# One bank per head for both scores, replication ahead of the last exponentials, memsets and the weight mean moved

### Which function is being tuned?

```python
x = x + conv_block(layernorm(x))      # window attention, see below
x = x + ffn(layernorm(x))             # 4 experts, best 2 of them, gelu

# conv_block, 8 heads of 12 channels, 16 windows of 4x4 tokens
xc  = mean of each window;  q, k, v = xc @ qkv_w.T
attn = q @ k.T * scale;     indices = top_k(attn, 4)
xo  = softmax(attn) @ v                               # 16 coarse tokens
a2  = softmax(Q_window @ K[the 4 chosen windows].T * scale)
yo  = a2 @ V[the 4 chosen windows]                    # 256 fine tokens
z   = 0.5 * dwconv3x3(repeat(xo, 4x4), dwx_w, dwx_b) + 0.5 * yo
out = dwconv3x3(z, dw_w, dw_b) @ pw_w.T + pw_b
```

### What was edited?

Both scores of a head now use the same bank (`SCORES`), the replication a bank of its own (`REPLICA`, that of head 0). TensorE lowers the first pair ahead of the third pair's `scores_a`, and replicates between the halves of the third pair's lowering. VectorE's three memsets stand behind the maxima and the replication. The column mean of the pointwise weights goes from ScalarE to VectorE, behind the maxima; GpSimd splits the first expert's weights ahead of its work on that mean. A filler matmul of 512 columns is added behind the wait for the first rstd, and in the head VectorE's steps change order. The banks of the later stages change places.

```diff
-        SCORE_A, SCORE_B, PV = (0, 1, 4, 5, 2, 3, 6, 7), (0, 1, 4, 5, 0, 1, 2, 3), (7, 4)
-        CONV, ZMAP = (0, 1), (COARSE, 3)
-        XT2, GATE, UP = (6, 7), 0, (2, 3, 4, 5)
-        Y = [(0, 0), (1, 1), (6, 6), (7, UP[0])]
+        SCORES, REPLICA, PV = (0, 1, 4, 5, 2, 3, 6, 7), 0, (1, 4)
+        CONV, ZMAP = (6, 7), (2, 3)
+        XT2, GATE, UP = (0, 1), 6, (2, 3, 4, 5)
+        Y = [(6, 6), (7, 7), (0, 0), (1, UP[0])]
...
 # GpSimd
             nc.gpsimd.tensor_tensor(xo_diag[:, :, :], ...).then_inc(xo_done, 1)
+            pool.wait_ge(w1_in, 16)
+            split_up(0)
             pool.wait_ge(pw_mean_done, 1)
             nc.gpsimd.tensor_scalar(pw_mid[:, 0:C], pw_sb, pw_mid[:, AT_MEAN:COLS], None, ALU.subtract)
             # five tap_w products
-            for e in range(EXPERTS):
+            for e in range(1, EXPERTS):
+                split_up(e)
...
 # ScalarE
-            nc.scalar.activation(pw_part[:, :], pw_sb, ACT.Copy, scale=1.0 / C, accum_out=pw_mid[:, AT_MEAN:COLS])
             for h in range(HEADS - 2):
                 exps(h)
...
 # VectorE, head
             low_weights(1, 1)
-            low_weights(0, 2)
             dve.wait_ge(pool_psum, CHUNKS)
             nc.vector.tensor_copy(pooled[:, :], bank(POOLED)[0:C, 0:NWIN])
-            dve.wait_ge(t_split, CHUNKS)
-            nc.vector.tensor_tensor(by_chunk(t_lo), turned, by_chunk(t_hi).bitcast(F32), ALU.subtract)
+            low_weights(0, 2)
             dve.wait_ge(qc_psum, 1)
             nc.vector.tensor_tensor(qbd[0:C, :, :], ...)
+            dve.wait_ge(t_split, CHUNKS)
+            nc.vector.tensor_tensor(by_chunk(t_lo), turned, by_chunk(t_hi).bitcast(F32), ALU.subtract)
...
 # VectorE, attention
-            nc.vector.memset(z_mid[:, :, :], 0.0)
-            nc.vector.memset(z_left[:, :, :], 0.0)
-            nc.vector.memset(g_prob[:, :, :], -1.0)
-            for t in range(PAIRS):
+            maxima(0, 2)
+            for t in range(1, PAIRS):
                 maxima(2 * t, 2)
+            nc.vector.bn_stats(pw_stats[:, :], pw_sb)
+            nc.vector.bn_aggr(pw_mid[:, AT_MEAN:AT_MEAN + 2], pw_stats[:, :])
             dve.wait_ge(rep_psum, 1)
             # up_a and upb_sb, from bank(REPLICA) in place of bank(COARSE)
+            nc.vector.memset(z_mid[:, :, :], 0.0)
+            nc.vector.memset(z_left[:, :, :], 0.0)
+            nc.vector.memset(g_prob[:, :, :], -1.0)
...
 # TensorE
             pe.wait_ge(rstd_done, 1)
+            keep_warm(WARM_RSTD, WARM_FIRST)
             keep_warm(WARM_RSTD, WARM_FIRST, 2)
...
+            pe.wait_ge(neg_ready, 1)
+            pe.wait_ge(a_max, 2)
+            lower((0, 1), 0)
             pe.wait_ge(kq_ready, PAIRS)
             scores_a(2)
-            pe.wait_ge(neg_ready, 1)
-            pe.wait_ge(a_max, 2)
-            lower(0, 0)
-            scores_b(0)
+            scores_b((0, 1))
             pe.wait_ge(a_max, 4)
             lower((2, 3), 0)
             scores_a(3)
             scores_b((2, 3))
             pe.wait_ge(a_max, 6)
-            pe.wait_ge(exp_done, 2)
-            lower(2, 0)
-            scores_b(2)
-            pe.wait_ge(a_max, HEADS)
-            lower(3, 0)
-            scores_b(3)
+            lower((4, 5), 0)
             pe.wait_ge(xo_done, 1)
+            pe.wait_ge(exp_done, 1)
             # two replication matmuls, into bank(REPLICA) in place of bank(COARSE)
+            scores_b((4, 5))
+            pe.wait_ge(a_max, HEADS)
+            lower((6, 7), 0)
+            scores_b((6, 7))
             weigh(0, 0)
             weigh(0, 1)
             weigh(1, 0)
             weigh(1, 1)
```

More of the change, by code:

```diff
@@ L112, in metaformer_image @@
         w1_hi, w1_lo = [sb(f"w1_{p}", [C + 1, UNITS, P], F32R) for p in ("hi", "lo")]
-        pw_part, pw_mid = sb("pw_part", [C + 1, C]), sb("pw_mid", [C + 1, COLS])
+        pw_stats, pw_mid = sb("pw_stats", [C + 1, 6]), sb("pw_mid", [C + 1, COLS + 1])
         tap_w = sb("tap_w", [C, len(PE_TAPS), COLS])
@@ L219, in metaformer_image @@
         z_psum, z_done, z_shifted, pw_psum = [sem(n) for n in ("z_psum", "z_done", "z_shifted", "pw_psum")]
-        pw_mean_done, pw_centred, x_centred = [sem(n) for n in ("pw_mean_done", "pw_centred", "x_centred")]
+        pw_stats_done, pw_mean_done, pw_centred, x_centred = [sem(n) for n in ("pw_stats_done", "pw_mean_done", "pw_centred", "x_centred")]
         conv_step = [sem(f"conv_step_{c}") for c in range(CHUNKS)]
@@ L299, in _, with split_up @@
                                     ALU.mult).then_inc(xo_done, 1)
+            def split_up(e):
+                some = slice(HCH * e, HCH * e + HCH)
+                nc.gpsimd.tensor_copy(w1_hi[:, some, :], w1_sb[:, some, :]).then_inc(w1_split, 1)
+                pool.wait_ge(w1_split, e + 1)
+                nc.gpsimd.tensor_tensor(w1_lo[:, some, :], w1_sb[:, some, :], w1_hi[:, some, :].bitcast(F32), ALU.subtract).then_inc(w1_parts, 1)
+            pool.wait_ge(w1_in, 16)
+            split_up(0)
             pool.wait_ge(small_in, 16)
@@ L305, in _ @@
             for n, k in enumerate(PE_TAPS):
-                nc.gpsimd.tensor_scalar(tap_w[:, n, :], pw_mid[0:C, :], small_sb[0:C, S_DW + k:S_DW + k + 1], None,
+                nc.gpsimd.tensor_scalar(tap_w[:, n, :], pw_mid[0:C, 0:COLS], small_sb[0:C, S_DW + k:S_DW + k + 1], None,
                                         ALU.mult).then_inc(taps_ready, 1)
-            pool.wait_ge(w1_in, 16)
-            for e in range(EXPERTS):
[L311 to L314, removed]
+            for e in range(1, EXPERTS):
+                split_up(e)
             for c in range(CHUNKS):
@@ L355, in exp_chunks @@
                 act.wait_ge(b_psum, h + 1)
-                scores = bank(SCORE_B[h]).rearrange("p (c q) -> p c q", c=CHUNKS)
+                scores = bank(SCORES[h]).rearrange("p (c q) -> p c q", c=CHUNKS)
                 nc.scalar.activation(probs[:, h, some, :], scores[:, some, :], ACT.Exp, scale=SCALE).then_inc(exp_done, 1)
@@ L376, in _ @@
                                  scale=ec_rec[:, 0:1]).then_inc(xo_scaled, 1)
-            act.wait_ge(small_in, 16)
-            nc.scalar.activation(pw_part[:, :], pw_sb, ACT.Copy, scale=1.0 / C, accum_out=pw_mid[:, AT_MEAN:COLS]).then_inc(pw_mean_done, 1)
             for h in range(HEADS - 2):
@@ L452, in _ @@
             low_weights(1, 1)
-            low_weights(0, 2)
             dve.wait_ge(pool_psum, CHUNKS)
             nc.vector.tensor_copy(pooled[:, :], bank(POOLED)[0:C, 0:NWIN]).then_inc(pooled_done, 1)
-            dve.wait_ge(t_split, CHUNKS)
-            nc.vector.tensor_tensor(by_chunk(t_lo), turned, by_chunk(t_hi).bitcast(F32), ALU.subtract).then_inc(t_parts, 1)
+            low_weights(0, 2)
             dve.wait_ge(qc_psum, 1)
@@ L463, in _ @@
                                     own_rows.unsqueeze(2).to_broadcast([C, HEADS, NWIN]), ALU.mult).then_inc(qbd_done, 1)
+            dve.wait_ge(t_split, CHUNKS)
+            nc.vector.tensor_tensor(by_chunk(t_lo), turned, by_chunk(t_hi).bitcast(F32), ALU.subtract).then_inc(t_parts, 1)
             dve.wait_ge(sc_psum, 1)
@@ L496, in _, with maxima @@
             nc.vector.reciprocal(ec_rec[:, :], ec_sum[:, :]).then_inc(ec_rec_done, 1)
+            def maxima(h, heads):
+                dve.wait_ge(a_psum, h + heads)
+                some = ps[:, SCORES[h]:SCORES[h] + heads, :].rearrange("p b (c k) -> p (b c) k", c=CHUNKS)
+                nc.vector.tensor_reduce(row_max[:, h:h + heads, :].rearrange("p h c -> p (h c)"), some, AX.X, ALU.max).then_inc(a_max, heads)
+            maxima(0, 2)
+            for t in range(1, PAIRS):
+                maxima(2 * t, 2)
+            dve.wait_ge(small_in, 16)
+            nc.vector.bn_stats(pw_stats[:, :], pw_sb).then_inc(pw_stats_done, 1)
+            dve.wait_ge(pw_stats_done, 1)
+            nc.vector.bn_aggr(pw_mid[:, AT_MEAN:AT_MEAN + 2], pw_stats[:, :]).then_inc(pw_mean_done, 1)
+            dve.wait_ge(rep_psum, 1)
+            dve.wait_ge(upc_in, 16)
+            dve.wait_ge(upb_in, 16)
+            nc.vector.tensor_tensor(up_a[:, :], bank(REPLICA)[:, 0:C], upc_sb[:, U_W:U_W + C], ALU.mult).then_inc(up_a_done, 1)
+            rows = slice(0, TAPS_B * NWIN)
+            nc.vector.tensor_tensor(upb_sb[rows, B_W:B_W + C], bank(REPLICA)[rows, P:P + C], upb_sb[rows, B_W:B_W + C],
+                                    ALU.mult).then_inc(up_a_done, 1)
             nc.vector.memset(z_mid[:, :, :], 0.0).then_inc(z_zero, 1)
@@ L499, in _ @@
             nc.vector.memset(g_prob[:, :, :], -1.0).then_inc(g_set, 1)
[L501 to L504, removed]
-            for t in range(PAIRS):
-                maxima(2 * t, 2)
-            dve.wait_ge(rep_psum, 1)
-            dve.wait_ge(upc_in, 16)
-            dve.wait_ge(upb_in, 16)
[L512 to L515, removed]
             dve.wait_ge(pv_psum, 1)
@@ L714, in scores_a @@
                         rows, _ = head_rows(h)
```

(52 more changed lines are left out.)

### What did one profiled run look like?

The page is one execution under the profiler, slowest core; times in us unless marked ns, Lnnn a source line. Parts: engine busy times, 40 slices in busy tenths (PEclk is TensorE's granted clock), DMA queues, the critical chain, the costliest instruction groups (busy, mean ns, idle before and its releaser), DMA issues.

```text
span 40.5 us, 897 instructions; the slowest of 8 cores (39.8 to 40.5 us)
## 1 busy us (share of the span) xinstructions
PE 36.9 (91%) x306; PEld 30.0 (74%) x306; DVE 25.3 (62%) x98; ACT 20.7 (51%) x55; POOL 18.5 (46%) x37
## 2 busy tenths in 40 slices
PE   1999999999999997999999999999999999999600
PEld 1243478996777894779599899737999999999500
DVE  0868677288999999204444597095510789996500
ACT  0391370467877479698030599624693355333000
POOL 3997650596000799999999800550079000000000
PEclk9999999999999999999999999999999999999999
DMA  0190649997989950100000000000000000000021
GB/s 0 16 157 7 125 54 209 213 145 159 289 220 238 255 193 20 24 0 0 0 0 0 0 0 8 16 0 0 0 0 0 0 0 0 0 0 0 0 57 40
DMA packets 1828, 2.47 MB, mean 61 GB/s; under 512 B 720, under 2 KB 1584, under 8 KB 1824
## 3 DMA queue, kind: packets, MB, share of 16 engines
q1 hardware_dynamic: 1616, 2.34, 26.0%
q10 hardware_dynamic: 208, 0.09, 1.4%
HBM read 2.33 MB, written 0.10 MB: 60 GB/s over the span
## 4 chain that ended last, share of the span: by engine, by line
PE 89%; ACT 3%; issue 1%; DVE 1%
PE ps L637 17%; PE ps L877 13%; PE ps L726 6%; PE ps L834 5%; PE ps L748 4%; PE ps L865 4%; PE ps L666 4%; PE ps L866 3%; PE ps L868 3%; PE ps L673 3%; PE ps L715 3%; ACT probs L357 3%; PE ps L739 2%; PE ps L806 2%; PE ps L756 1%; PE ps L675 1%
## 5 line engine op out<-in xcount | busy, mean ns | idle before, releaser
L637 PE MATMUL ps<-const-bfloat16-1.0 128*128 128x512 bf16 (+2 forms) x21 | 7.7, 494 | 0.8 <-PEq L990 0.8
L877 PE MATMUL ps<-w_sb,hid 128*128 128x96 f32 x48 | 6.6, 269 | 0.0
L417 ACT ACTIVATE hid<-ps 128x256 f32<-128x256 f32 x12 | 4.5, 383 | 3.7 <-PE ps L868 3.7
L877 PEld LDWEIGHTS ps<-w_sb,hid 128*128 128x128 f32 x48 | 6.1, 191 | 0.0
L637 PEld LDWEIGHTS ps<-const-bfloat16-1.0 128*128 128x128 bf16 x21 | 2.7, 131 | 3.4 <-issue 2.8
L357 ACT ACTIVATE probs<-ps 128x512 f32<-128x512 f32 (+1 forms) x10 | 4.4, 512 | 1.1 <-PE ps L739 1.1
L504 DVE TENSOR_REDUCE row_max<-ps 128x4 fp32r<-128x1024 f32 x4 | 4.6, 1206 | 0.0
L865 PE MATMUL ps<-t_hi,w_hi 97*128 97x256 f32 x12 | 4.2, 353 | 0.0
L314 POOL TENSOR_TENSOR w_lo<-w_sb,w_hi 97x384 fp32r<-97x384 f32 x4 | 4.0, 1001 | 0.3
L726 PE MATMUL ps<-neg_ident,row_max 64*128 64x128 f32 x32 | 3.3, 283 | 0.4 <-ACT probs L357 0.2
L866 PE MATMUL ps<-t_hi,w_lo 97*128 97x256 f32 x12 | 3.3, 281 | 0.0
(11 more groups left out here) (163 smaller groups left out, 82.9 us busy)
## 6 DMA issues: line engine op xcount, KB each, us to landing
w_sb<-in_w SPq DMA_DIRECT2D x1, 672.0 KB, 8.3
w_sb<-in_w SPq DMA_DIRECT2D x1, 576.0 KB, 9.0
upc_sb<-in_upc SPq DMA_DIRECT2D x1, 248.0 KB, 4.3
b_sb<-in_b SPq DMA_DIRECT2D x1, 192.0 KB, 9.0
choose_b<-in_choose SPq DMA_DIRECT2D x1, 112.0 KB, 3.2
ind_b<-in_ind SPq DMA_DIRECT2D x1, 104.0 KB, 2.1
small_sb<-in_small SPq DMA_DIRECT2D x1, 103.7 KB, 3.4
out<-acc SPq DMA_DIRECT2D x2, 48.0 KB, 1.5
```

The lines of the kernel that those rows point to most:

```text
L417: nc.scalar.activation(hid[:, n, :], bank(UP[n % len(UP)])[:, 0:TOK], ACT.Gelu).then_inc(hid_done, 1)
L637: nc.tensor.matmul(bank(k)[:, 0:blocks * P], ones(P), ones(blocks * P), start=True, stop=True)
L877: ins = nc.tensor.matmul(bank(Y[e][c])[:, C * c:C * c + C], hid[:, n, P * c:P * c + P], w2_sb[:, n, :], start=(j == 0 and (c == 0 or Y[e][ ...
```

### How fast was the old version?

| what | value |
|---|---|
| time, median of three (range) | 42.19 us (42.05 to 42.2) |
| the profiled execution: its time | 42.2 us |
| its span on the slowest core (core 6) | 40.5 us |
| spans of cores 0 to 7 | 39.8, 40.2, 40.2, 39.9, 40.0, 40.3, 40.5, 40.3 us |
| PE (TensorE) busy | 36.9 us, 91% |
| DVE (VectorE) busy | 25.3 us, 62% |
| ACT (ScalarE) busy | 20.7 us, 51% |
| POOL (GpSimd) busy | 18.5 us, 46% |
| waits of TensorE between 8 and 24 us | 0.2 us, on the exponentials, before `lower` of the third pair |
| GpSimd idle before the rstd of the second norm | 2.6 us |

### What happened to the run time?

New time over old: 1.0207, so slower.

The kernel takes 43.03 us (median of six, before 42.17 us in the same runs), a ratio of 1.0207 with a 95% interval of 1.0193 to 1.0222: 0.86 us slower, where 0.7 us faster was forecast. The six include one execution of 44.67 us, in which the cores of one die show a lower granted clock (down to 0.93); the ratio leaves it out. The profiled execution took 43.02 us; its slowest core is now core 1, with a span of 41.3 us.

What follows compares the result with a forecast made beforehand. Where the change acts, the slowest core (core 6) was taken as bound by TensorE's order of work. About -0.7 us in the middle, 0 for the head and nothing for GpSimd gave 41.5 us, range 41.0 to 42.1.

Steps and rivals of the forecast that it cites:

- the attention part: Middle of the kernel, from first row maxima to weighing of the values: TensorE's order gets shorter, about -0.7 us.
- the head with its added filler: Before the first useful matmul: 512 filler columns cost 0.21 to 0.43 us or pay for themselves; taken as 0, -0.3 to +0.4.
- GpSimd: Column mean comes about 3 us later, but 2.6 us of idle time before the second norm; taken as nothing.
- two handovers: First and third pair's lowering on TensorE: other work between the halves hides about 0.25 us each, 0.5 us less.
- a wait for free banks: Third pair's scores no longer wait for exponentials to free banks 0 and 1; 0.2 us less.
- The moved memsets: VectorE's memsets behind the maxima let the first maximum start up to 0.2 us before 11.81.
- The way to the other side: Filler costs 0.43 us, GpSimd's later splitting delays the second norm by the middle's gain: 42.6 us; slower by over 0.5%: 0.07.

### Why was the prediction wrong?

It forecast 0.7 us faster and the kernel became 0.86 us slower, mainly because GpSimd's weight splits fell on VectorE's convolution steps and held them (+0.96 us). Its sum had three terms: the attention part, the head with its added filler, and GpSimd.

**GpSimd: taken as nothing, measured as +0.96 us. This is the step that failed, and the main cause.** The prediction saw that GpSimd would get its column mean about 3 us later, and argued that 2.6 us of idle time before the second norm would absorb it. GpSimd's own work was indeed not late: it still waits 1.6 us for the squares. But its weight splits moved onto VectorE's convolution steps, and while a split's copy or subtraction reads SBUF, VectorE's step is held. One step took 1.04 us in place of 0.33 us, the first took 0.62 in place of 0.28 us, and the stretch from the first step to the squares grew from 2.30 to 3.26 us, with TensorE waiting 0.71 us in it, where it did not wait before. With the mean and the splits put back alone the kernel took 42.19 us, 0.84 us less. With one more split added to the kernel before, on the same steps and with nobody waiting for it, the time rose from 42.12 to 42.85 us, so neither the new banks nor the new order are needed for the loss. What the prediction asked was whether the engine would be late; it did not ask what else would be running when it worked. The timeline of the kernel before had the answer in two rows: the last split ended at 23.13 us, the first step began at 22.93 us, and there was no room to move either.

The Trainium skill (SBUF — State Buffer, section "Who interferes with whom") says that a VectorE instruction with two SBUF inputs contends with a GpSimd instruction that reads SBUF, but not with one that only writes it. The traces agree for the six two-input steps: they took 2.68 us beside a copy and a subtraction, and 1.85 us beside memsets over the same stretch. The first step, with one input, was held beside memsets too (0.62 us).

**The attention part: forecast -0.7 us, measured -0.33 us.** The forecast took 0.25 us each for two handovers (the second half of a pair's lowering waits for the first half in the same bank) and 0.2 us for a wait for free banks. The wait for the banks did go. On core 1, where the projection's matmuls took the same 0.34 us in both kernels, TensorE began the third pair's lowering 0.42 us earlier, counted from the coarse projection (8.70 us, before 9.12 us). But the handovers gave less than was taken for them.

The first pair gave little, because its lowering now waits for the first maxima, which end near 13.1 us; it begins at 13.23 us. The moved memsets let these maxima begin only 0.13 us earlier, and the first exponential came only 0.1 us earlier (7.79 us after the coarse projection, before 7.89 us). The third pair gave nothing: with the replication between its halves, TensorE needed 2.67 us from that lowering to the weighing, before 2.54 us. The fifth exponential did not come earlier either, because the replication now stands ahead of it: ScalarE stood idle 0.55 us before it, 0.33 us before the change. With the replication put behind the scores again (in a kernel that also had the mean, the splits and the filler as before) the gap went away, but nothing was gained, 41.95 against 41.86 us. There the last pair's lowering began 0.05 us after VectorE's last maxima ended. By these rows TensorE's order, the maxima and the exponentials end close together in this part, and moving one of them gains little; no run shows what earlier maxima would be worth. What is gained here is partly given back as well, since the steps then begin while the last split still runs, 0.14 us at the squares.

**The head: taken as 0, with -0.3 to +0.4 us around it, measured as +0.25 to +0.33 us.** Taking the filler out of the kernel after saved 0.25 us by the times, with overlapping intervals; taking it out where the mean and splits were already back saved 0.33 us (42.19 to 41.86 us), with intervals that do not touch. Both lie inside the stated range. The hope was that it brings the 2.4 GHz level earlier on the late cores. On some it may: with it five of eight cores began the projection by 6.02 us, in the kernel before two. But in the same profile the latest core began at 6.70 us, before at 6.34 us, and the slowest core is the time. On that core eleven fillers took 4.64 us, where ten had taken 4.21 us, so the added one was paid in full at the lower level, 0.43 us. That the price in time is smaller may be because it gives something back behind it: the first projection matmuls of the latest core then took 0.34 us, while in the kernel before those of the slowest core, core 6, took 0.51 us. The Trainium skill (TensorE: Matmul & The Clock Gate, Part 1) says that the moment of the rise differs between runs of one kernel. No run here shows one core in two executions of the same kernel; the cores of one execution do differ: in the kernel before the head's last filler took 0.38 us on core 7 at 5.91 us and 0.59 us on core 6 at 5.84 us.

The sum as measured: +0.96 - 0.33 + 0.25 us = +0.88 us, against 0.86 us in the times. The first two are medians of the profiles and the third is a difference of times, so that they meet this closely is in part luck. The new order of VectorE's steps in the head was not tried alone; what it is worth is inside these terms. The way to the other side that the prediction named had the right engine and the right filler, but the wrong mechanism (GpSimd late for the second norm), and only a small chance.

### What carries over to other kernels?

Before moving work on GpSimd, look at what VectorE does in the stretch where the work will land, not only at whether GpSimd has idle time: a copy and a subtraction that nobody waits for cost 0.73 us here. A gain ahead of such a stretch is also at risk when GpSimd's chain does not move with it, as the two engines then meet. And a filler matmul that every core must pass is paid by the slowest core, however many others it helps.

### What did the runs show of the hardware?

- VectorE's two-operand step from SBUF is held while a GpSimd instruction reads SBUF: begun 0.09 us after the start of a subtraction of 0.99 us, it took 1.04 us in place of 0.33 us. GpSimd is not slowed; its subtractions took 0.99 to 1.01 us with and without company.
- The hold ends about 0.2 us before the recorded end of GpSimd's instruction. The first step of the kernel after ended at 23.37 us; less its free length of 0.28 us that is 23.09 us, and the subtraction ends at 23.30 us in the record. The same working gives 22.77 and 22.96 us in the kernel with the mean and the splits put back.
- Memsets on GpSimd left the six two-operand steps at 1.85 us but held the one-operand step (0.62 us in place of 0.28 us). It began 0.18 us before the recorded end of the last subtraction, as in the kernel before, where it passed freely and no instruction of GpSimd followed. With a copy from SBUF following in place of the memset it also passed freely, in 0.28 us on core 4. Why the memset comes first and the copy does not stays open.
- VectorE's maxima, which read PSUM, ran beside a subtraction on GpSimd (14.86 to 15.87 us in the kernel after) with hardly a loss: four took 4.62 us, and 4.58 us on core 0 of the kernel before.
